# Projections of values and feed-forward with 128 tokens stationary, and a convolution cut into three pieces

**Trace summary.** The page is one execution under the profiler, slowest core; times in us unless marked ns, Lnnn a source line. Parts: engine busy times, 40 slices in busy tenths (PEclk is TensorE's granted clock), DMA queues, the critical chain, the costliest instruction groups (busy, mean ns, idle before and its releaser), DMA issues. The chain is left out here.

```text
span 4458.0 us, 227797 instructions
## 1 busy us (share of the span) xinstructions
PE 3879.2 (87%) x99554; PEld 2433.7 (55%) x99554; DVE 3232.3 (73%) x12790; ACT 2920.5 (66%) x4823; POOL 2773.4 (62%) x1847
## 2 busy tenths in 40 slices
PE   0799999999999999989999999899999996267998
PEld 0455555555555555555555555555555554146665
DVE  0588888888888888878878888888888885055333
ACT  4677777777777777767777777766666664003444
POOL 2477777777777777767777777677777776000000
PEclk9999999999999999999999999999999998667999
DMA  9333333333333333323333333222222222945999
GB/s 305 94 100 100 100 98 100 100 100 93 100 100 100 98 100 97 102 85 103 100 96 100 98 100 103 72 64 66 63 63 63 63 62 86 290 157 194 340 340 336
DMA packets 385448, 549.64 MB, mean 123 GB/s; under 512 B 28305, under 2 KB 242609, under 8 KB 383089
## 3 DMA queue, kind: packets, MB, share of 16 engines
q1 hardware_dynamic: 382416, 521.97, 37.8%
q10 hardware_dynamic: 288, 13.11, 1.4%
q0 software_dynamic: 1792, 0.52, 0.2%
HBM read 358.27 MB, written 176.16 MB: 120 GB/s over the span
## 5 line engine op out<-in xcount | busy, mean ns | idle before, releaser
L733 DVE SCALAR_TENSOR_TENSOR act_h<-bank,rstd,ffn_b 128x64 f32<-128x64 f32 x4096 | 808.8, 275 | 477.6 <-PE bank L799 477.0
L519 POOL TENSOR_TENSOR rstd<-vare,minus_half 128x16 f32<-128x16 f32 x256 | 744.4, 2908 | 564.6 <-DVE vare L724 564.6
L799 PE MATMUL bank<-xt,conv_w 64*32 64x512 f32 (+1 forms) x18432 | 1068.1, 595 | 20.1 <-issue 18.9
L533 POOL TENSOR_TENSOR act_f<-act_h 128x1024 f32<-128x1024 f32 x256 | 599.5, 2364 | 312.5 <-ACT act_h L630 312.5
L799 PEld LDWEIGHTS bank<-xt,conv_w 64*32 64x32 f32 x18432 | 426.6, 106 | 556.8 <-issue 543.1
L711 DVE BATCH_NORM_STATS2 stats<-x1t 128x6 f32<-128x64 f32 x4096 | 543.0, 211 | 102.6 <-ACT x1t L625 98.9
L612 ACT ACTIVATE hid<-bank,conv_b 128x512 f32<-128x512 f32 x256 | 161.9, 684 | 679.9 <-PE bank L799 679.9
L533 POOL TENSOR_TENSOR x1f<-x1t 128x1024 f32<-128x1024 f32 x256 | 600.1, 2364 | 0.0
L523 POOL TENSOR_TENSOR prob<-prob,rden 128x512 f32<-128x512 f32 x512 | 517.4, 1038 | 17.1 <-DVE rden L704 17.1
L799 PE MATMUL bank<-ffn_w,x 64*64 64x64 f32 x16384 | 313.9, 221 | 87.3 <-issue 86.6
L799 PEld LDWEIGHTS bank<-xw,g 64*64 64x64 f32 x16384 | 278.9, 136 | 182.9 <-issue 182.4
(11 more groups left out here) (144 smaller groups left out, 6696.6 us busy)
## 6 DMA issues: line engine op xcount, KB each, us to landing
xt<-in_x SPq DMA_DIRECT2D x624, 256.0 KB, 2.9
out<-stage SPq DMA_DIRECT2D x256, 512.0 KB, 8.0
xg<-in_x SPq DMA_DIRECT2D x384, 256.0 KB, 2.9
mode_columns<-zs SPq DMA_DIRECT2D x512, 80.0 KB
work<-mode_columns SPq DMA_DIRECT2D x40, 1024.0 KB, 10.8
xs<-in_x SPq DMA_DIRECT2D x8, 4096.0 KB, 20.8
w<-in_w ACTq DMA_DIRECT2D x2, 6400.0 KB, 55.2
xt<-in_x SPq DMA_DIRECT2D x8, 384.0 KB, 3.1
```

What stands on the lines that cost most here:

```text
L519: pool.tensor_tensor(rstd[:, q], vare[:, q], minus_half[:], ALU.pow).then_inc(rstd_ok[q], 1)
L533: pool.tensor_tensor(dst[:, k], src[:, 0], src[:, 1], op).then_inc(done[k], 1)
L733: last = v.scalar_tensor_tensor(out=act_h[:, q, h, a * C:a * C + C], in0=bank[B_F[q][a]][:, h * C:h * C + C], scalar=rstd[:, q, h, a:a + 1 ...
L799: return p.matmul(o, l, r, start=start, stop=stop, skip_group_check=True)
```

**Old kernel.**

| what | us or share |
|---|---|
| time, median of 3 (lowest, highest) | 4466.82 (4457.54, 4479.71) |
| profiled execution: time, span | 4459.82, 4458.0 |
| busy PE, DVE, ACT, POOL | 87%, 73%, 66%, 62% of the span |
| PE instructions: matmuls, weight loads | 99554, 99554 |

**Task.**

```python
qk = conv1x1(x, qk_w, qk_b); q, k = jnp.split(qk, 2, axis=1); v = conv1x1(x, v_w, v_b)
attn = softmax(einsum('ntc,nsc->nts', to_windows(q), to_windows(k)) * SCALE)   # windows of 8x8
ow = einsum('nts,nsc->ntc', attn, to_windows(v))
attn_out = conv1x1(from_windows(ow), out_w, out_b) * gate(mean of x)
ms = conv1x1(relu(conv3x3(x, ms1_w) + ms1_b), ms2_w, ms2_b)
x1 = x + attn_out + ms
h = gelu(layernorm(x1) @ fc1_w.T + fc1_b)
out = x1 + h @ fc2_w.T + fc2_b
# layer 1: 20x20 modes of out, mixed by w1, transformed back, blurred and masked
```

**Change tried.**

- A projection of values takes two windows (128 tokens) as the stationary operand, 64x128, instead of one at a time, 64x64; the windows lie in `xw` in another order so that the two are neighbours (`slots`). The feed-forward does the same with 128 columns of a row. Each call then has 16 matmuls in place of 32.
- PE issues the nine taps as 3, 4 and 2: three before the values of the second half, four before the feed-forward, two behind it. The wait for the first half's scores to be read comes before the first piece.
- At the end of a strip on PE, `convolved(1)` precedes the wait for the first half's probabilities, and the score projection of the next strip goes between `attended(0)` and `attended(1)`.
- DVE takes maxima and shift of the first half before the moments of the strip before. ACT sums the piece for the image mean earlier, and takes `values(1)` after both exponentials.

```diff
--- before.py
+++ after.py
@@ -403,6 +403,10 @@
             if isinstance(n1, int):
                 return n1 - 2, n1 - 1, n1, n1 + 1
             return e.snap(n1 - 2), e.snap(n1 - 1), n1, e.snap(n1 + 1)
+
+        def slots(j):
+            first = 16 * (j // 2) + j % 2
+            return slice(first, first + 15, 2)
 
         def loaded(e, n1, par):
 
@@ -524,7 +528,7 @@
                                    ALU.mult).then_inc(s_nrm[q][a], 1)
 
             def windows(par, j):
-                pool.tensor_copy(xw[:, 8 * j:8 * j + 8].rearrange("c k (h w) -> c k h w", w=WS),
+                pool.tensor_copy(xw[:, slots(j)].rearrange("c k (h w) -> c k h w", w=WS),
                                  xt[par][:, 1:WS + 1, 64 * j:64 * j + 64].rearrange("c h (k w) -> c k h w", w=WS))\
                     .then_inc(xw_ok[j], 1)
 
@@ -641,12 +645,13 @@
                 values(0, c0)
                 if since >= 2:
                     columns(0, c2)
+                if following is not None:
+                    gap_sum(s, c0)
+                if since >= 2:
                     columns(1, c2)
                 exponentials(0, c0)
+                exponentials(1, c0)
                 values(1, c0)
-                exponentials(1, c0)
-                if following is not None:
-                    gap_sum(s, c0)
                 relu(c0)
                 transposed(0, c0)
                 transposed(1, c0)
@@ -746,13 +751,12 @@
 
             def strip(n1, par, s, following, since=2, until=2):
                 c2, c1, c0, _ = counts(v, n1)
+                maxima(0, c0)
+                shifted(0, c0)
                 if since >= 1:
                     moments(1, 1 - par, c1)
-                maxima(0, c0)
-                shifted(0, c0)
+                    variance(1, c1)
                 maxima(1, c0)
-                if since >= 1:
-                    variance(1, c1)
                 shifted(1, c0)
                 denominators(0, c0)
                 denominators(1, c0)
@@ -809,7 +813,8 @@
                 for b in range(2):
                     for a in range(2):
                         k, c, o = 2 * j + (a ^ b), slice(a * C, a * C + C), slice(b * C, b * C + C)
-                        last = mm(bank[B_G[j][a ^ b]][o, :], g_w[c, :], xw[c, 8 * k:8 * k + 8].rearrange("c k w -> c (k w)"))
+                        last = mm(bank[B_G[j][a ^ b]][o, :].rearrange("c (k w) -> c k w", k=8), g_w[c, :],
+                                  xw[c, slots(k)])
                 last.then_inc(g_ps[j], 1)
 
             def project_values(q, n1):
@@ -818,11 +823,10 @@
                     p.wait_ge(xw_ok[j], n1)
                 p.sem_inc(ready, 1)
                 for k in range(8):
-                    for pp in range(2):
-                        for a in range(2):
-                            c = slice(a * C, a * C + C)
-                            last = mm(bank[B_V[q][a]][64 * pp:64 * pp + 64, 64 * k:64 * k + 64],
-                                      xw[c, window(q, pp, k // 2, k % 2)], val_w[c, :])
+                    for a in range(2):
+                        c = slice(a * C, a * C + C)
+                        both = xw[c, 16 * q + 2 * k:16 * q + 2 * k + 2].rearrange("c pp w -> c (pp w)")
+                        last = mm(bank[B_V[q][a]][:, 64 * k:64 * k + 64], both, val_w[c, :])
                 last.then_inc(v_ps[q], 1)
 
             def scores(q, n1):
@@ -836,7 +840,8 @@
                             w = window(q, pp, m, e)
                             for a in range(2):
                                 c = slice(a * C, a * C + C)
-                                last = mm(bank[B_S[q][a]][64 * e:64 * e + 64, 64 * k:64 * k + 64], g[c, w], xw[c, w])
+                                last = mm(bank[B_S[q][a]][64 * e:64 * e + 64, 64 * k:64 * k + 64], g[c, w],
+                                          xw[c, 16 * q + 2 * (2 * m + e) + pp])
                 last.then_inc(s_ps[q], 1)
 
             def components(r):
@@ -866,12 +871,9 @@
 
                 p.sem_inc(ready, 1)
                 for h in range(WS):
-                    for up in range(2):
-                        w0 = 128 * q + 64 * up
-                        for a in range(2):
-                            c = slice(a * C, a * C + C)
-                            last = mm(bank[B_F[q][a]][64 * up:64 * up + 64, C * h:C * h + C], x1[c, h, w0:w0 + 64],
-                                      ffn_w[c, :])
+                    for a in range(2):
+                        c = slice(a * C, a * C + C)
+                        last = mm(bank[B_F[q][a]][:, C * h:C * h + C], x1[c, h, 128 * q:128 * q + 128], ffn_w[c, :])
                 last.then_inc(f_ps[q], 1)
 
             def transpose_probs(q, n1):
@@ -929,18 +931,20 @@
                     components(0)
                     components(1)
                 scores(1, c0)
+                for a in range(2):
+                    p.wait_ge(s_sub[0][a], c0)
+                p.wait_ge(x_in[par], loaded(p, c0, par))
+                p.sem_inc(ready, 1)
+                convolve(taps_order[0:3], par)
                 p.wait_ge(v_ok[0], c0)
                 project_values(1, c0)
+                convolve(taps_order[3:7], par)
                 if since >= 2:
                     for r in range(2):
                         p.wait_ge(z_ok[r], c2)
                 if since >= 1:
                     feed_forward(0)
-                for a in range(2):
-                    p.wait_ge(s_sub[0][a], c0)
-                p.wait_ge(x_in[par], loaded(p, c0, par))
-                p.sem_inc(ready, 1)
-                convolve(taps_order, par).then_inc(c_ps, 1)
+                convolve(taps_order[7:9], par).then_inc(c_ps, 1)
                 p.wait_ge(v_ok[1], c0)
                 transpose_probs(0, c0)
                 for a in range(2):
@@ -949,15 +953,16 @@
                     feed_forward(1)
                 p.wait_ge(h_ok, c0)
                 transpose_probs(1, c0)
-                p.wait_ge(p_ok[0], c0)
-                convolved(0)
                 if since >= 1:
                     p.wait_ge(h2_ok[0], c1)
                 convolved(1)
+                p.wait_ge(p_ok[0], c0)
+                convolved(0)
                 attended(0, c0)
-                attended(1, c0)
+                p.wait_ge(p_ok[1], c0)
                 if until >= 2:
                     project_scores(0, cn)
+                attended(1, c0)
                 token_major(0, c0)
                 if until >= 2:
                     if since >= 1:
```

**Forecast.** PE was taken to set the pace, busy 25.86 us of a 27.39 us strip. Terms -1.4 + 0.4 + 0.2 = -0.8 us a strip, -102 us over 128, gave 4365 us; longer holes elsewhere made it 4355, range 4270 to 4445.

**Effect.** Change in run time: +3.4%.

The change made the kernel slower: 4623.15 us (median; 4620.88 to 4626.46) against 4473.26 us, a ratio of 1.0341 of the means, with a 95% interval of 1.0309 to 1.0373. That is about 150 us, or 1.2 us in each of the 128 strips.

The account below looks back on a forecast made before the run.

Parts of the forecast that it names:

- most should hide under the matmuls: In the four wide calls of a strip, the longer loads mostly overlap matmuls; charged 0.1 us a call, 0.4 us a strip.
- The rival: Wider loads on four calls not hidden at all: 1.9 us a strip, leaving +0.7 and 4560 us; chance of slower 0.13.
- The 30 ns: Estimated extra time at full clock of each 128-column load, from 53 ns more at about six tenths of the clock.
- The hole: PE's 1.36 us pause in the second half's values, from instructions arriving too slowly, should close: -1.4 us a strip.
- The smaller terms: No new wait at the convolution's earlier first piece, and two more switches of tile shape at 0.1 us each.
- no new wait at the first piece of the convolution: The earlier first piece waits for the shift, which DVE now does about 2.1 us earlier, so no added wait.
- Two more changes of tile shape: Two further switches of tile shape on PE in each strip, charged 0.1 us each.

**Why the prediction was wrong.**

The prediction was 4355 us, faster by 2.6%; the kernel came out at 4623 us, slower by 3.4%.

**The main cause: the load of 128 tokens sets the pace of four calls a strip.** A call of values or feed-forward (16 rounds of loads and matmuls) went from 1.16 to 2.00 us, 0.84 us more, and 16 times the 53 ns by which the median load record grew (135 to 188 ns) is 0.85 us. With the new order kept and the projections put back to 64 tokens alone, the kernel took 4349.5 us, 0.974 of the kernel before. With the 128-token operand alone in the old order it took 4564.0 us, 1.021 of it. In the changed kernel, doubling the moving columns in the feed-forward left the call at 2.00 us, and putting both images' matmuls on the same rows of the array took it to 3.71 us from start to start: a load of 128 columns takes about 116 ns, and what streams meanwhile doesn't count as long as it takes no longer. That the 128-token operand is the cause is shown; that it is its load, and not the matmul on the wider tile, rests on the growth of the load records.

The Trainium skill, "TensorE: Matmul & The Clock Gate", section "LDWEIGHTS (loading the stationary operand)", says that the load's time goes by the columns, columns / 1.2 in ns, and not by the depth. The trace agrees in the growth at full clock (53 ns for 64 columns more) and shows a little more in the whole (116 ns, where the Trainium skill gives 107). No run here varies the depth alone. The Trainium skill, "TensorE: Matmul & The Clock Gate", section "Weight-path perf modes — Fast Weight Load (FWL) and DoubleRow", says that the quick load of 128 columns is on only where the type is not float32; here, in float32, 128 columns brought no shortcut.

**The step that failed: "most should hide under the matmuls", 0.1 us a call.** The prediction saw that the load of twice the columns grows, but let most of that hide and charged 0.1 us a call, 0.4 us a strip. It measured 0.84 us a call, some 3.3 us a strip. For 64 tokens, a round of four tiles took 68 ns (1.09 us from start to start in 16 rounds). An estimate: the streaming of 64 columns takes about 56 ns of it (the convolution's taps stream 512 columns, eight tiles abreast, 144 records in 8.14 us), and a load of 64 columns about 63 ns (116 less 53). So load and streaming were about balanced, and a longer load with the same streaming could not hide. That the number of rounds stays 16 was seen; that a round is as long as the longer of load and streaming was not applied.

**The rival was the right one but too cheap.** The prediction's strongest way to slower was that the wider loads are not hidden at all; it gave 30 ns for each load, 1.9 us a strip, and 4560 us. The 30 ns came from two kinds of load in the mode mixing behind the main part, 215 ns for 64 columns and 268 ns for 128, the difference scaled from a clock of six tenths. They ran at two clocks. Granted clock (last but two) in windows of the kernel before, the first with loads of 128 columns, partly at the full level of 2.4 GHz and partly at 1.2, the second with those of 64 columns, all at 1.2:

```profile
3950.00:3960.00 10.00, 7.55 (x30) 3.85 (x22) 2.19 (x4) 0.00 (x0) 0.00 (x0) 0.69 0.01 2
...
3970.00:3980.00 10.00, 10.00 (x174) 10.00 (x172) 6.72 (x8) 3.34 (x24) 0.00 (x0) 0.50 0.01 2
```

At full clock the second 64 columns cost 53 ns, 0.85 us a call and 3.4 us a strip; at half clock they cost 107 ns (the longest loads of the windows `xw` in the kernel before and the changed one, 228 and 335 ns, ran there). That 268 less 215 is also 53 is luck.

**The hole was read rightly, and was larger than the strip that was read.** The prediction took 1.4 us a strip from one pause of PE that no semaphore ends, at the end of a stretch of short matmuls; over 60 strips these pauses came to 1.85 us a strip, and the change closed them. It took it that PE's instructions come too slowly there. Two runs bear that out: with the 128-token operand alone, which halves the records in these calls, the waits ended by nothing visible fell from 111.0 to 4.2 us in 1700 us; with the new order alone, which keeps all the records but puts convolution taps between, to 30.7 us. The trace bears it out too, in a DMA queue that the page of the profile lists as "instruction" (packets, MB, share of 16 engines), in the kernel before and in the changed one:

```profile
q8 instruction: 764, 12.52, 1.2%
```

```profile
q8 instruction: 636, 10.42, 0.9%
```

That is 63 bytes for each matmul or load record of PE in both kernels, so the queue brings PE's instructions. In the kernel before, between 1000 and 2700 us, 92 of the 96 waits ended 1.2 to 1.6 us after such a packet had landed, where only 8% of all the time in that stretch lies so; each packet held about 251 records, and 95% of them started 3.5 us or more after the one ahead. A dense call of 64 tokens uses up 128 records in 1.09 us, or 251 in 2.1 us; a call of 128 tokens takes 7.6 us for as many. So the dense calls outran the supply. Why a packet comes no sooner, and why PE starts only some 1.4 us after it, stays open. What the prediction missed is that either half of the change closes most of the holes, so the second half has little left to gain.

**The smaller terms held.** The prediction expected no new wait at the first piece of the convolution, and none came. Two more changes of tile shape were charged 0.2 us a strip; cutting the convolution cost 0.3 us (8.26 us for three pieces, 7.94 us for nine taps in one stretch).

The sum with measured terms, all from start to start: about +3.3 us a strip for the four wide calls (7.7 us, where the old ones without holes took about 4.4 us), +0.3 us for the cut convolution, and about -2.5 us for the holes; the strip grew by 1.2 us. The holes cost more than the 1.85 us that the waits show, because a wait is counted only from the modelled end of the last matmul, and short stalls leave none. One of them in the kernel before:

```profile
2120.51 0.80 PE L799 MATMUL bank<-xw,g 64*64 64x64 f32 x37
2122.24 0.68 PE L799 MATMUL bank<-xw,g 64*64 64x64 f32 x27 [0.93 <-issue]
2122.85 0.62 PE L799 MATMUL bank<-x1f,colb 128*32 128x512 f32 x2
```

The call took 2.34 us from start to start, 1.25 us more than the 1.09 us of a whole one, and the row shows 0.93 us of it as a wait.

**What to carry to other kernels.**

Fewer, wider matmuls are not fewer cycles. Where the moving operand is short, a round here took as long as the longer of load and streaming, so keep the load as short as the streaming (putting the wide operand on the moving side is another way, which no run here tried), and compare load rows only at one granted clock. Count the instructions of a dense stretch: here PE used up 251 records in 2.1 us, and a packet of them seldom came sooner than 3.5 us after the last. Long-streaming work between dense calls closed most of such holes, but once a hole is closed, a second remedy for it only adds its own cost.

**What the runs showed of the hardware.**

- Load and streaming overlap on the same rows of the array. With 128 moving columns a load of 116 ns and a streaming of about 113 ns (an estimate: 128 columns at the 56 ns per 64 columns of the convolution's taps) went in rounds of 121 ns. The Trainium skill, "TensorE: Matmul & The Clock Gate", section "The mechanism", says in its list that a load overlaps running matmuls only when the row groups differ, and ahead of it that PE also pulls a load forward when it goes to the background weight buffer. One after the other on each group would be some 229 ns a round, so here the measurement decides against that "only".
- With both images' feed-forward on the same rows, the granted clock fell behind those calls, to a mean of 0.65 in this window of that kernel, a mix of its two levels of 1.2 and 2.4 GHz, and was back at 1.00 in the next:

```profile
2212.46:2225.38 12.92, 12.92 (x98) 7.90 (x97) 6.32 (x32) 3.85 (x7) 6.89 (x6) 0.65 0.38 108
2228.00:2240.00 12.00, 11.99 (x273) 7.34 (x263) 10.40 (x50) 10.74 (x18) 7.67 (x4) 1.00 0.31 88
```

  In the first, eight transposes took 1.97 us in place of 1.09 us, though PE was busy all the while; just before it, PE had worked through a call that used half of its rows. In that kernel's main part the clock stood at 1.2 GHz for 795 us in all, in the changed kernel's for about 38 us. That can account for most of the step from the 5080 us that the doubled calls alone would give to 5427 us.
